# Scan stage: the soft-plus of the fourth channel block two steps later, the next in-projection at step 7 in place of step 4

## What was changed

The product, the activations and the subtractions of block 3 of each batch move two steps later. The logarithm of blocks 2 and 3, the multiply behind it and the last addition move one step later. The in-projection of block 0 of the next batch moves from step 4 to step 7. What is computed stays the same.

```diff
     POOL_CONV, PE_CONV = (0,), (1, 2, 3)
-    PE_IN = {4: (0, None), 8: (1, 0), 9: (1, 1), 10: (2, 0), 11: (2, 1), 12: (3, 0), 13: (3, 1)}
+    PE_IN = {7: (0, None), 8: (1, 0), 9: (1, 1), 10: (2, 0), 11: (2, 1), 12: (3, 0), 13: (3, 1)}
     ACT_UP = {9: 0, 12: 1, 14: 2, 16: 3}
     ACT_U = {17: (0, 1), 19: (2, 3)}
     FIRST_SOFT = {"raw": {}, "abs": {0: [1]}, "ln": {2: [1]}, "floor": {1: [1]}, "log": {3: [1]}, "dt": {4: [1]}}
-    OWN_SOFT = {"raw": {0: [2], 2: [3]}, "abs": {2: [2], 4: [3]}, "ln": {8: [2, 3]}, "floor": {3: [2], 5: [3]},
-                "log": {9: [2], 10: [3]}, "dt": {10: [2], 11: [3]}}
+    OWN_SOFT = {"raw": {0: [2], 4: [3]}, "abs": {2: [2], 6: [3]}, "ln": {9: [2, 3]}, "floor": {3: [2], 7: [3]},
+                "log": {10: [2], 11: [3]}, "dt": {11: [2], 12: [3]}}
```

## The program it belongs to

```python
def _L0_xattn_ref(hidden_states, z, in_proj_w, conv_w, conv_b, x_proj_w, dt_proj_w, dt_proj_b, A_log, D):
    x = jnp.einsum('bld,ed->bel', hidden_states, in_proj_w)
    xc = jax.lax.conv_general_dilated(x, conv_w, ...)
    x = silu(xc + conv_b[None, :, None])
    x_dbl = jnp.einsum('bdl,ed->bel', x, x_proj_w)
    dt_low, Bm, Cm = jnp.split(x_dbl, [dt_rank, dt_rank + d_state], axis=1)
    dt = jnp.einsum('brl,dr->bdl', dt_low, dt_proj_w)
    dt = jax.nn.softplus(dt + dt_proj_b[None, :, None])
    A = -jnp.exp(A_log)
    ...
    def step(state, inp):
        d, b, c, u = inp
        dA = jnp.exp(d[..., None] * A)
        state = state * dA + (d * u)[..., None] * b[:, None, :]
        y = jnp.einsum('bdn,bn->bd', state, c)
        return (state, y)
    _, ys = jax.lax.scan(step, state0, (dt_t, B_t, C_t, u_t))
    y = jnp.moveaxis(ys, 0, 2)
    y = y + D[None, :, None] * x
    y = y * silu(z)
    return jnp.swapaxes(y, 1, 2)
```

## The kernel as it stood

| | |
|---|---|
| time, median of 3 runs | 3053.31 us (3050.89 to 3059.13) |
| the profiled execution | 3055.48 us |
| its span | 3053.7 us |
| granted TensorE clock, mean | 0.923 |
| first and last scan (L1693) start | 710.1 and 1224.1 us |
| busy in the span: PE, DVE, ACT, POOL | 86%, 62%, 48%, 38% |
| busy from 710 to 1228 us: PE, DVE, ACT, POOL | 394.69, 497.13, 311.43, 384.70 us |

### Its profile

One profiled execution on the slowest core, in us unless ns is written; L12 is line 12 of the kernel. 1 busy time (PEld: TensorE's weight loads), 2 busy tenths in 40 slices (PEclk: granted clock), 3 DMA queues, 4 the chain that ended last, 5 costly groups with the idle time before them and its releaser, 6 DMA issues.

```text
span 3053.7 us, 50551 instructions
## 1 busy us (share of the span) xinstructions
PE 2623.9 (86%) x20138; PEld 1427.1 (47%) x20154; DVE 1903.3 (62%) x2978; ACT 1459.2 (48%) x2605; POOL 1147.6 (38%) x1072
## 2 busy tenths in 40 slices
PE   7889999886887866899989898988769999999787
PEld 5666666552332322688644454544433333333244
DVE  4343343437999999566265656657646666677377
ACT  4342424226656664234263553626316666666355
POOL 0545454515877776000153426162232333331000
PEclk9899999897988988999989999899879999999899
DMA  3323131412304140323333323244165445442301
GB/s 94 91 63 91 55 100 53 106 43 103 132 1 145 40 141 14 152 85 121 128 115 111 101 84 93 98 135 143 36 143 117 104 106 116 105 110 52 127 28 42
DMA packets 196766, 284.50 MB, mean 93 GB/s; under 512 B 84388, under 2 KB 86468, under 8 KB 195636
## 3 DMA queue, kind: packets, MB, share of 16 engines
q1 hardware_dynamic: 196532, 281.27, 31.6%
HBM read 192.08 MB, written 63.31 MB: 84 GB/s over the span
## 4 chain that ended last, share of the span: by engine, by line
PE 41%; DVE 10%; issue 4%; ACT 4%; POOL 2%; DMA 2%; SPq 1%; DVEq 0%; ACTq 0%; POOLq 0%
PE ps L236 8%; PE ps L3625 4%; PE ps L3638 4%; PE ps L2065 4%; PE ps L2076 4%; PE ps L3557 3%; PE ps L3574 2%; PE ps L3608 2%; PE ps L2731 1%; PE ps L3562 1%; DVE arena L2994 1%; PE ps L2739 1%; DMA arena<-arena 1%; DVE arena L1669 1%; DVE arena L2992 1%
## 5 line engine op out<-in xcount | busy, mean ns | idle before, releaser
L236 PE MATMUL ps<-arena 128*128 128x512 f32 (+3 forms) x1280 | 471.7, 521 | 15.2 <-ACT arena L2831 6.1
L3810 DVE TENSOR_REDUCE cross<-ps 128x1 f32<-128x512 f32 x512 | 327.5, 685 | 175.8 <-PE ps L3608 175.7
L3718 ACT ACTIVATE cross<-ps 128x512 f32<-128x512 f32 x512 | 276.6, 592 | 156.0 <-PE ps L3625 155.5
L1701 POOL TENSOR_TENSOR arena<-arena 128x1024 f32<-128x1024 f32 x128 | 305.9, 2393 | 119.6 <-DVE arena L1693 119.4
L236 PEld LDWEIGHTS ps<-arena 128*128 128x128 f32 (+2 forms) x1296 | 193.9, 155 | 245.5 <-issue 174.1
L1717 PE MATMUL ps<-arena 128*128 128x512 f32 x512 | 268.9, 667 | 37.9 <-POOL arena L1701 37.6
L1693 DVE TENSOR_TENSOR_SCAN arena<-ps,arena 128x1024 f32<-128x1024 f32 x128 | 291.4, 2277 | 9.4 <-ACT ps L1684 9.3
L1684 ACT ACTIVATE ps<-arena 128x511 f32<-128x511 f32 x256 | 165.1, 679 | 158.1 <-DVE arena L1693 157.9
L609 POOL TENSOR_TENSOR arena<-arena 128x31 f32<-128x31 f32 (+15 forms) x217 | 133.0, 613 | 223.3 <-DMA arena<-d_a 206.9
L1717 PEld LDWEIGHTS ps<-arena 128*128 128x128 f32 x512 | 105.5, 214 | 192.2 <-issue 125.0
L3625 PE MATMUL ps<-cross,cross 50*128 50x512 f32 x512 | 156.0, 503 | 32.5 <-ACT cross L3718 22.8
(11 more groups left out here) (360 smaller groups left out, 5138.2 us busy)
## 6 DMA issues: line engine op xcount, KB each, us to landing
arena<-d_bc SPq DMA_DIRECT2D x32, 1024.0 KB, 5.4
cross<-d_parts SPq DMA_DIRECT2D x192, 128.0 KB, 4.6
arena<-d_x SPq DMA_DIRECT2D x16, 1024.0 KB, 5.3
d_parts<-cross SPq DMA_DIRECT2D x32, 512.0 KB, 3.5
d_x<-arena SPq DMA_DIRECT2D x48, 256.0 KB, 2.5
arena<-in_D_wlm SPq DMA_DIRECT2D x12, 1024.0 KB, 6.2
d_signs<-arena SPq DMA_DIRECT2D x32, 256.0 KB, 2.1
arena<-arena SPq DMA_DIRECT2D x64, 128.0 KB, 2.1
```

Source lines behind the costliest of these rows:

```text
L236: ins = pe.e.matmul(ps[:m, :n], lhsT(k), rhs(k), start=(k == 0), stop=(k == chunks - 1))
L1701: pool.e.tensor_tensor(h, h, s.bc[turn % s.SLOTS][:, 1], ALU.mult).then_inc(*pool.up("scan_hC"))
L3718: act.e.activation(s.E[:, k % 2, j], s.rexp.bank((u, i)), ACT.Exp).then_inc(*s.rexp.empty(act, (u, i)))
L3810: dve.e.tensor_reduce(s.mx[:, u % 2, t, h:h + 1], s.rmax.bank((u, m)), AX.X, ALU.max, negate=True).then_inc(*s.rmax.empty(dve, (u, m)))
```

## Expected

The prediction took the scan to be bound by VectorE, which waits little in some 518 us. Batches 0 to 3 summed as +1.1 +1.0 +0.5 -1.7, about +1 us, giving 3054 us; range 3047 to 3060 us.

## Measured

The kernel needs nearly the same time, 0.38% less.

| | before | after |
|---|---|---|
| time, median of 10 runs each | 3058.9 us (3046.84 to 3063.49) | 3046.57 us (3039.59 to 3051.27) |
| ratio, 95% interval | | 0.9962 (0.9951 to 0.9973) |
| the profiled execution | 3055.48 us | 3042.43 us |
| its span | 3053.7 us | 3040.7 us |
| granted TensorE clock, mean | 0.923 | 0.924 |

The change makes the kernel 0.38% faster, 12.3 us by the medians; 3054 us and no change that counts was forecast. The spans of the profiled executions differ by 13.0 us, and 10.8 of them lie between the first and the last scan.

What follows compares the result with a forecast made beforehand.

Steps and rivals of the forecast that it cites:

- the scans' waits for decays at step 6 in batches 1 to 3: Scans held by late decays behind block 3's activations: 1.39, 2.03 and 1.71 us; up to 5.1 us falls away.
- Loses 1 us with nothing gained: Batch 0: the first sum of TensorE's full stretch comes about 1 us later, no wait is removed; +1.1 us.
- The sums set the end of the stretch: TensorE's full stretch, batches 0 to 2: first sum about 1 us later; batches 1 and 2 lose about 1 us net.
- GpSimd's subtractions behind the first conv tap: They wait behind a tap needing the next batch's in-projection; with that in-projection, first sum about 1 us later, batches 0 to 2.
- The long way to the slower side: In-projection delays GpSimd's subtractions, then logarithm and next decay; three batches lose 3 to 4 us each: 3064 us; slower 0.08.

## Looking back

### Why the prediction was wrong

**The main cause of the outcome.** Block 3's activations on ScalarE and its subtractions on GpSimd no longer stand ahead of the work of step 6 (a step is one set of decays, one drive, one scan and one weighing). From the start of step 5's scan to that of step 7's, batch 0 took 10.94 us before and 7.36 after, and batches 1 to 3 took 12.03 to 12.05 us before and 9.75 or 9.76 after. That is 10.4 us, where the stretch from the first to the last scan became 10.8 us shorter (514.0 to 503.2 us). VectorE's waits for decays fell from 9.3 to 1.1 us. With the in-projection moved alone, these waits were 8.6 us and the stretch took 512.0; with block 3's product, activations and subtractions moved as well, and the logarithm left in its place, they were 1.4 us and the stretch took 501.9.

**The wait was seen, but in batches 1 to 3 it was not what set the time.** The prediction counted the scans' waits for decays at step 6 in batches 1 to 3, up to 5.1 us, and 6.9 us came free there by step 7 (2.3 in each). The time was set by GpSimd: two subtractions of 1.26 and 1.27 us stood right ahead of its weighing of step 6, and VectorE's multiply of dt and u, which overlaps the weighing, lasted until it was over. With the in-projection moved alone, and in batches 1 and 2 of the kernel with the soft-plus later in batch 0 alone, the waits for decays ran from 1.09 to 1.63 us against 1.39 to 1.92 before, and the scan of step 7 still came 12.02 to 12.05 us behind that of step 5: the multiply made up for the difference. The prediction had the subtractions only as a cost at their new place, not as one at their old. Activations and subtractions moved together in every run, so the share of each is read from the traces and was not measured apart.

**"Loses 1 us with nothing gained" for batch 0.** This step failed most plainly: batch 0 was forecast at +1.1 us and measured at -2.6. It held the largest wait, 3.49 us. The reason there is another one: the activations waited 4.69 us for GpSimd's addition for block 1, not for TensorE. The table that the prediction read had five waits with 9.3 us in sum and 3.5 us for the longest, and the three that it placed came to 5.1. With the soft-plus later in batch 0 alone, that batch fell from 129.2 to 126.6 us.

**"The sums set the end of the stretch", so that the gain is eaten up in batches 1 and 2.** The forecast was +1.0 and +0.5 us; measured were -2.1 and -0.3. The mechanism failed. The stretch in which TensorE is full does not begin with the projections. It begins with the sums of block 1, and these wait for VectorE's gate product of step 10, for which TensorE had idled 2.28 us in batch 1. When VectorE comes there sooner, the stretch starts sooner: 3.7 us in batch 1, by the batch's own first scan, of which most of the last 1.4 us comes from a multiply that the later logarithm moved behind the gate product. The first sum behind it began 2.9 us sooner, not 1 us later. The waits of drives for sums fell from 5.6 to 3.4 us in all; in batches 1 and 2 none is left. Sums are not far off, though: with the logarithm left in its place VectorE was quicker in these batches, and the waits for sums came to 6.1 us in all. The in-projection moved alone did not cost the 1 us a batch either; it gave 2.0 us, nearly all in batch 1, where a sum ran in 1.88 us at full clock in place of 3.33 at a granted clock of 0.66.

Yet of the soft-plus's move little is left in these two batches: with the in-projection alone at step 7 they took 130.2 us each, with the whole change 130.0. It is longer instructions of VectorE that ate it, and not sums: a soft-plus multiply of 2.82 us in place of 1.25, and at step 14 a multiply of dt and u of 1.9 in place of 0.8.

**GpSimd's subtractions behind the first conv tap.** The prediction had them push the first sum back at their new place, together with the in-projection by about 1 us. That was too large: after the gate product the first sum waited 0.55 us for GpSimd in batch 1. The long way to the slower side, with the logarithm holding up the next decay, did not come: all waits for decays together are 1.1 us.

**No term for durations.** The prediction priced VectorE's instructions as fixed. Their lengths moved: the soft-plus multiplies took 3.0 us more in sum, and in batch 3, where 1.7 us was forecast, 5.8 came (122.4 to 116.7 us). There 1.6 us is the decay's wait, 2.2 one multiply of four elements that went from 2.35 to 0.16 us, 1.1 the two soft-plus multiplies (1.75 and 0.68 us before, 0.69 and 0.67 after), 0.6 the multiply of dt and u (2.35 to 1.76) and 0.6 an addition of four elements (0.73 to 0.17); a new wait of 0.2 us stands against them. With the logarithm left in its place batch 3 took 120.1 us: the 3.5 us between come with the later logarithm and its multiply (the subtractions stood one step earlier there as well), and the prediction had no term for them.

**The size.** Forecast was +1 us and 3054 us, in a range from 3047 to 3060; the time is 3046.57 us, just below it, and the ratio 0.9962 (0.9951 to 0.9973). Beside it the kernel before has a median of 3058.9 us over ten runs, 5.6 above the three-run median that the forecast started from, so the miss in the difference is 13 us and larger than the miss in the time.

**What stays open.** With the in-projection at step 5 and the soft-plus as in the change, the stretch took 497.9 us, 5.3 less than with the change. Waits for sums make up 1.7 of that and shorter instructions of VectorE most of the rest; how much of it would come back under another change of the order was not tried. Some 2 us of the profiled difference lie outside the scans and were not followed; the runs of one kernel spread by more than that.

### What to carry to other kernels

Place every entry of a wait table before pricing a change: find the stretch of each, until their sum is the row's total. A wait is worth only what the next instruction that depends on another engine lets through: the waits of 1.4 to 1.9 us in batches 1 to 3 stood under GpSimd's queue, and shorter ones gave nothing as long as the queue was the same. An entry that waits in an engine's order costs through what stands behind it, so move it behind the short, urgent work, and let it wait there; here ScalarE idles longer for the product after the change, and no scan waits for it. Before calling a stretch bound by one engine, look at what its first instruction waits for.

### What the runs showed of the hardware

Where a VectorE instruction with two inputs in SBUF and GpSimd's weighing overlapped, no idle time shows ahead of the one that came second; it shows as long. The multiply of 4 elements a partition took 0.16 us when it began 0.02 us ahead of GpSimd's weighing and 2.35 us when it began 0.02 us behind; the soft-plus multiply of 512 elements took 0.67 to 2.82 us. It goes both ways: in the kernel with only batch 0's soft-plus later, the multiply of dt and u in batch 3 began 0.13 us ahead of the weighing and took 0.74 us, and the weighing took 2.82 us in place of 2.35. With the in-projection alone moved it began 0.14 us behind and took 2.76. So a shift of less than 0.3 us moved the next scan by 2 us, 5.43 us behind the one before in place of 7.46. The drive (1.19 to 1.23 us) and the scan (2.26 to 2.29 us over all 128), which have one input in PSUM, did not change. The Trainium skill, page "SBUF — State Buffer", section "Who interferes with whom", has it that a VectorE instruction with at most one SBUF input, outside the two-port modes, does not contend with GpSimd; the steady times of the drives agree.
